# Router statistics from one product per tile, in an adaLN block with gated linear attention and a mixture of experts

## The chip, the cores and the metric

The kernel runs on all 8 cores of one Trainium2 chip, one batch entry to a core; the cores do not talk to each other. The metric is the device time of the slowest core in microseconds (us). Three runs of the kernel before gave a median of 88.01 us (87.94 to 88.22).

## The reference

Each core has 1024 tokens of 128 channels. Its computation, cut to what matters:

```
h = layernorm(x) * (1 + ca) + sa
q, k, v = h Wq, h Wk, h Wv ;  beta = sigmoid(h Wbeta + b)
state_t = state_{t-1} * beta_t + k_t * sum(v_t)      # along the tokens
z = h + (q * state) Wo + b_o
x2 = x + ga * (ln_g * normalized(z) + ln_b)
h2 = layernorm(x2) * (1 + cb) + sb
logits = (normalized(h2) * gamma + beta) Wgate       # 8 experts
w = softmax(logits), all but the largest two set to 0
out = x2 + gb * sum_e w_e * gelu(h2 W1_e) W2_e
```

The router normalizes h2 over its channels once more. So it needs, for every token, the mean and the mean of squares of h2 beside the 8 logits. All data are 32-bit floats.

## The kernel before, in words

The tokens lie in 8 tiles of 128 in three groups: A has 2 tiles, B has 4 and C has 2. Each engine has one queue written out by hand (the lists at lines 375 to 405 for POOL, 510 to 596 for ACT, 892 to 1040 for DVE and 1203 to 1315 for PE), and semaphores join the queues. An engine runs its list strictly in order, so one entry that waits holds up all that stand behind it.

A group passes through these steps. `stats`, `moments`, `add_epsilon` (DVE) and `rstd` (POOL, line 344, a power) give a layernorm's scale; `normalize` applies it token-major, on DVE or ACT; `turn_n1` (PE) transposes it, `modulate_h` (ACT) makes h. PE projects v, beta, k and q from h (line 1051); ACT makes `vsum` and the tanh for beta; DVE does `key_value`, `scan` and `read_state`. `z_from_h` and `z_from_o` (PE, lines 1138 and 1144) add up z in PSUM. DVE takes its statistics (`stats("z")`), centres it (`center_z`, line 667) and makes x2 (`residual_a`, line 677), which needs `rstd("z")` and `add_shift` from POOL. A second layernorm follows, `turn_n2` transposes it into the bank ps2, and ACT reads ps2 three times: `modulate_h2` (h2), `round_h2` (a rounded copy) and `square_h2` (squares of h2 less the mean of its shift). `low_h2` on DVE makes the remainder of the rounding.

`route` (lines 1157 to 1168) does two small products for each tile: h2 by 9 columns (8 gate columns and one of 1/128, which gives the mean), and the squares by one column of 1/128. DVE then does `router_mean`, `router_mean_square`, `router_variance`, `router_epsilon`, POOL a power, and DVE the scaling, the two largest, and the softmax up to `combine`.

The experts: `up` (lines 1180 to 1187) fills one of 3 banks and waits until the gelu of three chunks ago has emptied it. Experts 0 to 3 of group A are one 32-bit product of two instructions; all others are three products of rounded parts. `down` (line 1198) fills one of 2 banks and waits until `add_expert` (DVE, line 811) of two experts ago has been done, and `add_expert(g, 0)` waits for `combine(g)`. The first `down` of each expert waits for `gate_w2` on POOL (line 357). POOL also makes the remainders of W1 (`split_w1`, line 350). `keep_warm` puts products of constants into PE's queue where it would be idle (line 1057): 96 of them in all, up to the end of the second transpose of group A.

Of the kernel before, what the change touches and what calls it, by code (L numbers as in the profile page):

```python
# [13 lines left out]
P = 128  # L14
# [30 lines left out]
def adaln_moe_kernel(nc, x, small, wmod, attn, w1T, w2T, out):  # L45
# [9 lines left out]
    with ExitStack() as ctx:  # L55
# [6 lines left out]
        def sem(name):  # L62
            return ctx.enter_context(nc.semaphore(name))
# [48 lines left out]
        gate_w = sb("gate_w", [P, E + 1])  # L112
        MEAN, MEAN_SQUARE = E, E + 1
        LOGITS = E + 2
        mean_shift = sb("mean_shift", [P, 1])
# [31 lines left out]
        square_cm = sb("square_cm", [P, SEQ])  # L147
# [100 lines left out]
        square_done = sem("square_done")  # L248
# [51 lines left out]
        def over_experts(per_token, g):  # L300
            return per_token[:, g.at_tiles].rearrange("p (t o) -> p t o", o=1).broadcast_to([P, g.tiles, E])

# [26 lines left out]
        def _(pool):  # L329
# [49 lines left out]
            split_w1(4)  # L379
            rstd("1", C)  # L380
            gate_w2(0)
            rstd("2", A)
            gate_w2(1)
            gate_w2(2)
            gate_w2(3)
            gate_w2(4)
            gate_w2(5)
            gate_w2(6)
            gate_w2(7)
            rstd("3", A)  # L390
# [3 lines left out]
            rstd("z", B)  # L394
            add_shift(B)
            rstd("2", B)
            add_shift(C)
            rstd("z", C)
            split_w1(0)
            split_w1(1)  # L400
            split_w1(2)
            split_w1(3)
            rstd("2", C)
            rstd("3", B)
# [4 lines left out]
        def _(act):  # L409
# [80 lines left out]
            def square_h2(g):  # L490
# [18 lines left out]

            repeat_beta()  # L510
            modulate_h(A)
# [12 lines left out]
            round_w1(3)  # L524
            vsum(B)
            beta_root(B)
            normalize("1", C)
            beta(B)
            bias_h(B)
            square_h2(A)  # L530
            modulate_h2(A)
            round_h2(A)
            gelu(A, 0, 0)
            gelu(A, 0, 1)
            gelu(A, 1, 0)
# [3 lines left out]
            exp_root(A)  # L539
            gelu(A, 3, 0)  # L540
            modulate_h(C)
            gelu(A, 3, 1)
            bias_h(C)
            gelu(A, 4, 0)
            gelu(A, 4, 1)
            vsum(C)
            gelu(A, 5, 0)
            gelu(A, 5, 1)
            gelu(A, 6, 0)
            gelu(A, 6, 1)  # L550
            gelu(A, 7, 0)
            beta_root(C)
            gelu(A, 7, 1)
            beta(C)
            normalize("2", B)
            round_h2(B)
            modulate_h2(B)
            square_h2(B)
            gelu(B, 0, 0)
            gelu(B, 0, 1)  # L560
            normalize("2", C)
            gelu(B, 1, 0)
            gelu(B, 1, 1)
            round_h2(C)
            gelu(B, 2, 0)
            exp_root(B)
            gelu(B, 2, 1)
            modulate_h2(C)
            gelu(B, 3, 0)
            gelu(B, 3, 1)  # L570
            square_h2(C)
            gelu(B, 4, 0)
            gelu(B, 4, 1)
            gelu(B, 5, 0)
            gelu(B, 5, 1)
            gelu(B, 6, 0)
            exp_root(C)
            gelu(B, 6, 1)
            gelu(B, 7, 0)
            gelu(B, 7, 1)  # L580
            gelu(C, 0, 0)
# [18 lines left out]
        def _(dve):  # L600
# [87 lines left out]
            def logits_of(g):  # L688
                return ps2[:, 0:g.tiles * LOGITS].rearrange("p (t k) -> p t k", k=LOGITS)

            def router_mean(g):
                dve.wait_ge(logits_ps_done, nth(g))
                nc.vector.tensor_scalar(mean_3[:, g.at_tiles], logits_of(g)[:, :, MEAN], mean_shift[:], None,
                                        ALU.subtract).then_inc(mean_3_done, 1)
# [17 lines left out]
            def scale_logits(g):  # L712
# [3 lines left out]
                nc.vector.tensor_tensor(scaled_logits[:, g.at_tiles], logits_of(g)[:, :, 0:E],  # L716
                                        over_experts(ln_r["3"], g), ALU.mult).then_inc(logits_scaled, 1)
# [161 lines left out]
            def center_gate():  # L879
# [7 lines left out]
                nc.vector.tensor_copy(mean_shift[:], ps2[:, 3 * E:3 * E + 1])  # L887
# [6 lines left out]
            half_beta_bias()  # L894
            fold_gamma()
            silu_gate()
            moments("1", A)
            silu()
            add_epsilon("1", A)
# [21 lines left out]
            moments("1", C)  # L921
            center_gate()
            residual_a(A)
            add_epsilon("1", C)
# [11 lines left out]
            router_variance(A)  # L936
            router_epsilon(A)
            stats("z", B)
            scale_logits(A)
            moments("z", B)  # L940
            bias_logits(A)
            center_z(B)
            sort_logits(A)
            add_epsilon("z", B)
            below_top(A)
            index_top(A)
            exp_denominator(A)
            mark_top(A)
# [3 lines left out]
            residual_a(B)  # L952
            exp_square(A, 0)
            stats("2", B)
            exp_square(A, 1)
            moments("2", B)
            sum_exps(A)
            choose_exps(A)
            add_epsilon("2", B)
            invert_sum(A)  # L960
            combine(A)
            add_expert(A, 0)
# [391 lines left out]
```

## Time and profile before

| | |
|---|---|
| median of 3 runs | 88.01 us |
| the profiled execution's own time | 87.79 us |
| its span, from the first to the last instruction (slowest core) | 85.6 us |
| what lies around the span | 2.2 us |
| spans of the 8 cores | 84.6 to 85.6 us |
| PE busy | 80.6 us, 94% |
| DVE, ACT, POOL busy | 55.0, 42.9, 26.5 us |

The profile is of one execution on its slowest core. Times are counted from the span's start. PE is TensorE, DVE VectorE, ACT ScalarE, POOL GpSimd. The ends of matmuls are modelled and overlap, so the distance between two starts tells more of PE than the duration of one. One 32-bit product on PE is two instructions in the trace; a transpose, or a product of rounded operands, is one.

### The profile page before, as it was taken

Reading aid. Unit: us, or ns where it says so; the run is one execution under the profiler, and the core shown is the slowest. Engines: PE = TensorE matmul, PEld = TensorE weight load, DVE = VectorE, ACT = ScalarE, POOL = GpSimd, SP = SyncE. Lnnn points to the kernel's source line nnn. Section 1 sums busy time; section 2 is a strip of 40 time slices with the busy share of each in tenths; the row PEclk is TensorE's granted clock in tenths of the full one; section 3 lists DMA queues with packets and bytes.
Section 4 is the critical chain, followed back from the end, with each engine's and each line's share of the span. In section 5 each row is a group of like instructions: output and inputs, shape, how many; then the busy total and the mean of one; then the engine's idle time right before and its main releaser. Section 6 shows DMA issues by size and latency. Waiting matters only on the chain.

```text
span 85.6 us, 1859 instructions; the slowest of 8 cores (84.6 to 85.6 us)
## 1 busy us (share of the span) xinstructions
PE 80.6 (94%) x616; PEld 73.8 (86%) x616; DVE 55.0 (64%) x260; ACT 42.9 (50%) x98; POOL 26.5 (31%) x41
## 2 busy tenths in 40 slices
PE   5999999997999998999999999999999999999960
PEld 5998988545999997999899878999998999999950
DVE  0258497869999498979953686599764327252250
ACT  4315649998607797619324999060007252513600
POOL 4030147699979906107944000300000000000000
PEclk9999999999999999999999999999999999999998
DMA  0998995000000000000010000000000000300001
GB/s 17 200 258 202 311 374 184 4 0 0 0 0 0 11 0 0 0 0 0 0 65 8 0 0 0 0 0 0 8 0 0 0 0 0 122 8 0 4 0 61
DMA packets 1737, 3.93 MB, mean 46 GB/s; under 512 B 320, under 2 KB 960, under 8 KB 1472
## 3 DMA queue, kind: packets, MB, share of 16 engines
q1 hardware_dynamic: 1584, 3.81, 14.8%
q8 instruction: 5, 0.08, 0.3%
q14 instruction: 4, 0.03, 0.1%
q10 hardware_dynamic: 144, 0.01, 0.1%
HBM read 3.29 MB, written 0.52 MB: 45 GB/s over the span
## 4 chain that ended last, share of the span: by engine, by line
PE 81%; POOL 7%; issue 4%; DVE 2%; ACT 2%; DVEq 0%; POOLq 0%
PE down_ps L1198 34%; PE up_ps L1184 8%; PE up_ps L1185 8%; PE up_ps L1187 8%; PE down_ps L1057 7%; PE up_ps L1180 4%; POOL r L344 3%; PE ps L1051 2%; PE ps L1166 2%; PE ps L1138 2%; PE ps L1165 2%; PE ps L1144 2%; PE ps L1047 2%; ACT beta_tanh L468 1%; DVE n_tm L627 1%
## 5 line engine op out<-in xcount | busy, mean ns | idle before, releaser
L507 ACT ACTIVATE hidden_cm<-up_ps 128x256 f32<-128x256 f32 (+1 forms) x48 | 21.2, 458 | 25.6 <-PE up_ps L1187 21.1
L1198 PE MATMUL down_ps<-w_gated,hidden_cm 128*128 128x128 f32 x256 | 31.4, 276 | 0.0
L1198 PEld LDWEIGHTS down_ps<-w_gated,hidden_cm 128*128 128x128 f32 x256 | 30.1, 192 | 0.5 <-issue 0.2
L811 DVE SCALAR_TENSOR_TENSOR x_tm<-down_ps,comb_tm,x_tm 128x128 f32<-128x128 f32 x64 | 18.6, 344 | 13.3 <-PE down_ps L1198 12.9
L1184 PE MATMUL up_ps<-h_hi,w_hi 128*128 128x256 f32 (+1 forms) x40 | 14.6, 366 | 0.0
L344 POOL TENSOR_TENSOR r<-ve,minus_half 128x2 f32<-128x2 f32 (+1 forms) x9 | 7.7, 856 | 21.7 <-DVE ve L619 11.9
L1185 PE MATMUL up_ps<-h_hi,w_lo 128*128 128x256 f32 (+1 forms) x40 | 13.1, 327 | 0.0
L1187 PE MATMUL up_ps<-h_lo,w_hi 128*128 128x256 f32 (+1 forms) x40 | 13.1, 327 | 0.0
L1057 PE MATMUL down_ps<-warm 128*128 128x128 bf16 x96 | 9.2, 262 | 1.1 <-DVE warm L872 1.1
L1057 PEld LDWEIGHTS down_ps<-warm 128*128 128x128 bf16 x96 | 8.3, 124 | 1.9 <-DVE warm L872 1.1
L1187 PEld LDWEIGHTS up_ps<-h_lo,w_hi 128*128 128x128 f32 x40 | 7.5, 188 | 0.7
L1184 PEld LDWEIGHTS up_ps<-h_hi,w_hi 128*128 128x128 f32 x40 | 7.6, 189 | 0.6
L1185 PEld LDWEIGHTS up_ps<-h_hi,w_lo 128*128 128x128 f32 x40 | 7.6, 190 | 0.6
L444 ACT ACTIVATE n_tm<-x_tm,nmr,r 128x128 f32<-128x128 f32 x12 | 5.0, 482 | 4.4 <-DVE nmr L635 4.4
L357 POOL TENSOR_TENSOR w_gated<-w,rows 128x256 f32<-128x256 f32 x8 | 6.7, 866 | 0.0
L350 POOL TENSOR_TENSOR w_lo<-w,w_hi 128x256 fp32r<-128x256 f32 x8 | 6.1, 789 | 0.0
L607 DVE BATCH_NORM_STATS2 bn<-x_tm 128x6 f32<-128x128 f32 x16 | 3.7, 281 | 2.8 <-DMA x_tm<-in_x 2.8
L1051 PE MATMUL ps<-h_cm,made_w 128*128 128x512 f32 (+1 forms) x12 | 4.7, 496 | 0.0
L344 POOL TENSOR_TENSOR r_z<-ve_z,minus_half 128x2 f32<-128x2 f32 (+1 forms) x3 | 2.4, 805 | 6.3 <-DVE ve_z L619 6.2
L1180 PE MATMUL up_ps<-h_cm,w 128*128 128x256 f32 x16 | 4.2, 383 | 0.0
L627 DVE TENSOR_SCALAR n_tm<-x_tm,mv,r 128x128 f32<-128x128 f32 x4 | 2.0, 550 | 1.7 <-POOL r L344 1.7
L1047 PE MATMUL ps<-ident,n_tm 128*128 128x128 f32 x14 | 2.5, 280 | 0.6 <-DVE n_tm L627 0.6
(127 smaller groups left out, 101.8 us busy)
## 6 DMA issues: line engine op xcount, KB each, us to landing
w<-in_w1T SPq DMA_DIRECT2D x1, 1024.0 KB, 8.8
w<-in_w2T SPq DMA_DIRECT2D x1, 1024.0 KB, 11.7
attn_in<-in_attn SPq DMA_DIRECT2D x1, 264.0 KB, 4.0
x_tm<-in_x SPq DMA_DIRECT2D x2, 128.0 KB, 5.8
x_tm<-in_x SPq DMA_DIRECT2D x1, 256.0 KB, 4.2
wmod_sb<-in_wmod SPq DMA_DIRECT2D x1, 256.0 KB, 5.4
out<-x_tm SPq DMA_DIRECT2D x2, 128.0 KB, 1.9
out<-x_tm SPq DMA_DIRECT2D x1, 256.0 KB, 2.4
```

The lines of the kernel that those rows point to most:

```text
L344: nc.gpsimd.tensor_tensor(ln_r[ln][:, g.at_tiles], ln_ve[ln][:, g.at_tiles], minus_half[:, 0:g.tiles], ALU.pow).then_inc(r_done[ln], 1)
L350: nc.gpsimd.tensor_tensor(w1_lo[:, of_e], w1[:, of_e], w1_hi[:, of_e].bitcast(F32), ALU.subtract)\
L357: nc.gpsimd.tensor_tensor(w2_gated[:, e], w2[:, e], rows[:, GATE_B:GATE_B + 1, :].broadcast_to([P, 2, P]), ALU.mult)\
L507: nc.scalar.activation(hidden_of(g, e)[:, f], src, ACT.Gelu).then_inc(gelu_done, 1)
L811: ins = nc.vector.scalar_tensor_tensor(out=x2_tm[:, at], in0=down_ps[:, j % DOWN_BANKS, tile(t)], scalar=comb_tm[:, g.first_tile + t, e:e ...
L1051: return nc.tensor.matmul(dst[:, 0:g.n], weights, h_cm[:, g.tok], start=True, stop=True)
L1057: nc.tensor.matmul(down_ps[:, 0, 0:P], warm[:], warm[:], start=True, stop=True)
L1180: nc.tensor.matmul(dst, w1[:, w], h2_cm[:, g.tok], start=True, stop=True).then_inc(up_done, 1)
L1184: nc.tensor.matmul(dst, w1_hi[:, w], h2_hi[:, g.tok], start=True, stop=False)
L1185: nc.tensor.matmul(dst, w1_lo[:, w], h2_hi[:, g.tok], start=False, stop=False)
L1187: nc.tensor.matmul(dst, w1_hi[:, w], h2_lo[:, g.tok], start=False, stop=True).then_inc(up_done, 1)
L1198: ins = nc.tensor.matmul(down_ps[:, j % DOWN_BANKS, tile(t)], hidden_of(g, e)[:, f, tile(t)], w2_gated[:, e, f, :], start=f == 0, stop=f == 1)
```

## The change

The router's two products per tile become one. `square_h2` becomes `center_h2`: ACT writes h2 less its mean shift into a wider tile `routed`, of 137 columns for each token tile (128 of data, 8 gate columns, one of 1/128). `route` multiplies the data by the whole of its own 137 columns. The diagonal of the first 128 columns holds each token's sum of squares, and `router_variance` sums it with the identity as a mask, one `tensor_tensor_reduce` on DVE per tile. A bank of 512 holds three tiles, so the fourth of group B goes into the free half of ps0. `center_gate` writes the gate and mean columns for all 8 tiles. `router_mean` is now a copy. Apart from that all four queues get a new order, and `keep_warm` has 81 products for 96.

```diff
+        ROUTED = P + E + 1
+        GATE, MEAN = slice(P, P + E), P + E
+        ROUTED_PER_BANK = BANK // ROUTED
...
+        routed = sb("routed", [P, TILES, ROUTED])
+        diagonal = sb("diagonal", [P, TILES, P])
+        def routes_of(g):
+            fit = min(g.tiles, ROUTED_PER_BANK)
+            parts = [(g.first_tile, ps2[:, 0:fit * ROUTED].rearrange("p (t k) -> p t k", k=ROUTED))]
+            if fit < g.tiles:
+                parts.append((g.first_tile + fit, ps0[:, BANK // 2:BANK // 2 + (g.tiles - fit) * ROUTED]
+                              .rearrange("p (t k) -> p t k", k=ROUTED)))
...
-                nc.scalar.activation(square_cm[:, g.tok], ps2[:, 0:g.n], ACT.Square, scale=scales[:, 1:2],
-                                     bias=shift_mid[:]).then_inc(square_done, 1)
+                nc.scalar.activation(routed[:, g.at_tiles, 0:P], by_tile(ps2[:, 0:g.n]), ACT.Identity,
+                                     scale=scales[:, 1:2], bias=shift_mid[:]).then_inc(routed_done, 1)
...
-                nc.vector.tensor_tensor(var_3[:, g.at_tiles], minus_square_3[:, g.at_tiles],
-                                        logits_of(g)[:, :, MEAN_SQUARE], ALU.add).then_inc(var_3_done, 1)
+                for tiles, cols in routes_of(g):
+                    for t in range(tiles.start, tiles.stop):
+                        ins = nc.vector.tensor_tensor_reduce(
+                            diagonal[:, t], cols[:, t - tiles.start, 0:P], ident[:], scale=1.0 / P,
+                            scalar=minus_square_3[:, t:t + 1], op0=ALU.mult, op1=ALU.add, accum_out=var_3[:, t:t + 1])
...
-                nc.vector.tensor_tensor(gate_w[:, 0:E], gate_gamma[:], ps2[:, E:2 * E], ALU.subtract)
-                nc.vector.tensor_copy(gate_w[:, MEAN:], mean_w[:, 0:1])
+                nc.vector.tensor_tensor(routed[:, :, GATE], over_tiles(gate_gamma[:]), over_tiles(ps2[:, E:2 * E]),
+                                        ALU.subtract)
+                nc.vector.tensor_copy(routed[:, :, MEAN], mean_w[:, 0:TILES])
...
-                for t in range(g.tiles):
-                    at = tile(g.first_tile + t)
-                    cols = ps2[:, t * LOGITS:(t + 1) * LOGITS]
-                    nc.tensor.matmul(cols[:, 0:E + 1], h2_cm[:, at], gate_w[:], start=True, stop=True)
-                    ins = nc.tensor.matmul(cols[:, MEAN_SQUARE:MEAN_SQUARE + 1], square_cm[:, at], mean_w[:, 0:1],
-                                           start=True, stop=True)
+                for tiles, cols in routes_of(g):
+                    for t in range(tiles.start, tiles.stop):
+                        ins = nc.tensor.matmul(cols[:, t - tiles.start], routed[:, t, 0:P], routed[:, t],
+                                               start=True, stop=True)
```

The queues, as far as the prediction speaks of them (the new order only):

```
POOL  rstd 1A, 1B, zA; add_shift A; split_w1 4; add_shift B; rstd 1C, 2A; split_w1 5,6,7,0,1; gate_w2 0;
      split_w1 2,3; gate_w2 1,2; rstd 3A, zB; gate_w2 3,4; rstd 2B, zC; gate_w2 5,6; add_shift C; gate_w2 7; ...
DVE   ... center_z A; moments 1C; add_epsilon 1C; residual_a A; center_gate; stats 2A ...
      low_h2 A; router_mean, _mean_square, _variance A; stats, moments, add_epsilon zB; router_epsilon A;
      center_z B; scale_logits, bias_logits A; residual_a B; sort A; stats 2B; below, index A; moments 2B;
      mark_top A; add_epsilon 2B; exp_denominator, exp_reciprocal, choose, exp_base A; mean_part 2B;
      key_value C; exp_square A; scan C; exp_square A; read_state C; sum_exps .. combine A; add_expert A0;
      stats zC; add_expert A1; moments, add_epsilon zC; add_expert A2; low_h2 B; add_expert A3, A4;
      center_z C; router_mean, _mean_square, _variance B; add_expert A5 ...
ACT   ... gelu A5,1; gelu A6,0; exp_root A; gelu A6,1; beta_root C; beta C; normalize 2B; gelu A7,0; A7,1;
      modulate_h2 B; round_h2 B; center_h2 B ...
PE    keep_warm 44, modulation_a, keep_warm 3, turn_n1 A, keep_warm 10, project_k, beta, v, q A; modulation_b;
      z_from_h A; keep_warm 5; z_from_o A ... project_k, q B; turn_n2 A; keep_warm 3; z_from_h B; up A0,0; A0,1;
      route A; z_from_o B; turn_n1 C; up A1,0 .. A3,0; project_v C; up A3,1 .. A6,0; project_q C; up A6,1;
      project_beta C; down A0; project_k C; down A1; up A7,0; A7,1; z_from_h C; z_from_o C; turn_n2 B;
      down A2, A3, A4; route B; up B0,0; down A5, A6; up B0,1; down A7; up B1,0; down B0 ...
      the end: up C4,0 .. C7,1; down C4, C5, C6, C7
```

## Rows read from the trace of the kernel before

**Rows 1.** The page: busy time of each engine, and the granted clock in 40 slices.
```profile
PE 80.6 (94%) x616; PEld 73.8 (86%) x616; DVE 55.0 (64%) x260; ACT 42.9 (50%) x98; POOL 26.5 (31%) x41
PEclk9999999999999999999999999999999999999998
```
**Rows 2.** The waits of PE: line, waited for, us in total, times, longest.
```profile
...
PE ps L1051 <- ACT beta_tanh L468: 0.3, 1, 0.3
```
**Rows 3.** The chain of waits: start us, us, what.
```profile
6.63 0.47 PE down_ps L1057 x8
...
19.98 0.44 PE ps L1047 x2
...
23.06 0.23 PE ps L1165 x2
23.29 0.22 PE ps L1166 x2
...
25.40 1.73 PE up_ps L1180 x8
...
29.23 0.12 PE up_ps L1185
...
74.63 1.78 PE down_ps L1198 x16
...
82.70 0.35 DVE x_tm L811
```
**Rows 4.** Timeline of PE at `z_from_o(B)`: start us, us, engine, line, operation.
```profile
23.37 1.14 PE L1144 MATMUL ps<-attn_in,o_cm 128*128 128x128 f32 x8
```
**Rows 5.** Timeline of DVE, 15 to 26 us.
```profile
15.23 0.14 DVE L885 COPY gate_w<-mean_w 128x1 f32<-128x1 f32 x1
...
16.93 0.75 DVE L619 TENSOR_SCALAR ve<-mv 128x2 f32<-128x2 f32 x1
...
18.50 1.43 DVE L627 TENSOR_SCALAR n_tm<-x_tm,mv,r 128x128 f32<-128x128 f32 x2 [0.75 <-POOL r L344]
...
22.33 0.69 DVE L658 TENSOR_TENSOR o_cm<-ps,state_cm 128x512 f32<-128x512 f32 x1
...
24.42 0.16 DVE L704 TENSOR_TENSOR var<-minus_square,ps 128x2 f32<-128x2 f32 x1
...
24.69 0.88 DVE L607 BATCH_NORM_STATS2 bn_z<-ps 128x6 f32<-128x128 f32 x4
```
**Rows 6.** Timeline of DVE, 30 to 53 us.
```profile
30.13 1.13 DVE L677 SCALAR_TENSOR_TENSOR x_tm<-ps,r_z,xb_tm 128x128 f32<-128x128 f32 x4 [1.38 <-POOL xb_tm L371]
...
32.50 0.14 DVE L780 TENSOR_REDUCE exp_sum<-power 128x2 f32<-128x16 f32 x1
...
32.63 0.17 DVE L619 TENSOR_SCALAR ve<-mv 128x4 f32<-128x4 f32 x1
...
33.19 1.32 DVE L811 SCALAR_TENSOR_TENSOR x_tm<-down_ps,comb_tm,x_tm 128x128 f32<-128x128 f32 x4
34.43 0.41 DVE L643 TENSOR_TENSOR kv_cm<-ps,vsum_cm 128x256 f32<-128x256 f32 x1
...
36.10 0.41 DVE L658 TENSOR_TENSOR o_cm<-ps,state_cm 128x256 f32<-128x256 f32 x1
...
46.83 0.37 DVE L728 MAX8 top<-logits 128x8 f32<-128x8 f32 x4
...
51.81 1.13 DVE L811 SCALAR_TENSOR_TENSOR x_tm<-down_ps,comb_tm,x_tm 128x128 f32<-128x128 f32 x4
```
**Rows 7.** Timeline of POOL, 16 to 30 us.
```profile
16.93 0.73 POOL L357 TENSOR_TENSOR w_gated<-w,rows 128x256 f32<-128x256 f32 x1
...
18.43 5.94 POOL L357 TENSOR_TENSOR w_gated<-w,rows 128x256 f32<-128x256 f32 x7
...
27.74 1.01 POOL L344 TENSOR_TENSOR r_z<-ve_z,minus_half 128x4 f32<-128x4 f32 x1
28.71 1.28 POOL L371 TENSOR_TENSOR xb_tm<-x_tm,rows 128x512 f32<-128x512 f32 x1
```

More of the change, by code:

```diff
@@ L301, in over_experts @@
             return per_token[:, g.at_tiles].rearrange("p (t o) -> p t o", o=1).broadcast_to([P, g.tiles, E])
+        def routes_of(g):
[4 more added lines that the diff above has]
+                              .rearrange("p (t k) -> p t k", k=ROUTED)))
+            return [(slice(first, first + cols.shape[1]), cols) for first, cols in parts]
         @block.sync
@@ L524, in _ @@
             round_w1(3)
+            beta_root(B)
             vsum(B)
-            beta_root(B)
+            bias_h(B)
+            beta(B)
             normalize("1", C)
-            beta(B)
-            bias_h(B)
-            square_h2(A)
             modulate_h2(A)
+            center_h2(A)
             round_h2(A)
@@ L951, in _ @@
             exp_base(A)
-            residual_a(B)
+            mean_part("2", B)
+            key_value(C)
             exp_square(A, 0)
-            stats("2", B)
+            scan(C)
             exp_square(A, 1)
-            moments("2", B)
+            read_state(C)
             sum_exps(A)
             choose_exps(A)
-            add_epsilon("2", B)
             invert_sum(A)
@@ L962, in _ @@
             add_expert(A, 0)
+            stats("z", C)
             add_expert(A, 1)
-            key_value(C)
-            mean_part("2", B)
-            scan(C)
+            moments("z", C)
+            add_epsilon("z", C)
             add_expert(A, 2)
-            read_state(C)
+            low_h2(B)
             add_expert(A, 3)
             add_expert(A, 4)
-            stats("z", C)
-            moments("z", C)
-            add_epsilon("z", C)
             center_z(C)
+            router_mean(B)
+            router_mean_square(B)
+            router_variance(B)
             add_expert(A, 5)
-            low_h2(B)
+            router_epsilon(B)
+            residual_a(C)
             add_expert(A, 6)
-            residual_a(C)
-            add_expert(A, 7)
             stats("2", C)
+            scale_logits(B)
             moments("2", C)
             add_epsilon("2", C)
-            router_mean(B)
-            router_mean_square(B)
+            bias_logits(B)
+            add_expert(A, 7)
+            sort_logits(B)
             mean_part("2", C)
-            router_variance(B)
-            router_epsilon(B)
-            scale_logits(B)
-            bias_logits(B)
-            sort_logits(B)
+            index_top(B)
             below_top(B)
-            index_top(B)
             mark_top(B)
@@ L1005, in _ @@
             add_expert(B, 0)
+            add_expert(B, 1)
+            add_expert(B, 2)
+            low_h2(C)
             router_mean(C)
@@ L1234, in _ @@
             z_from_o(B)
-            down(A, 0)
+            turn_n1(C)
             up(A, 1, 0)
@@ L1239, in _ @@
             up(A, 2, 1)
-            down(A, 1)
             up(A, 3, 0)
-            turn_n1(C)
+            project_v(C)
             up(A, 3, 1)
@@ L1249, in _ @@
             up(A, 6, 0)
+            project_q(C)
             up(A, 6, 1)
+            project_beta(C)
+            down(A, 0)
+            project_k(C)
+            down(A, 1)
             up(A, 7, 0)
-            project_q(C)
-            project_beta(C)
             up(A, 7, 1)
-            project_k(C)
+            z_from_h(C)
+            z_from_o(C)
+            turn_n2(B)
             down(A, 2)
             down(A, 3)
-            z_from_h(C)
             down(A, 4)
-            z_from_o(C)
-            turn_n2(B)
+            route(B)
+            up(B, 0, 0)
             down(A, 5)
             down(A, 6)
+            up(B, 0, 1)
             down(A, 7)
-            up(B, 0, 0)
-            up(B, 0, 1)
-            route(B)
+            up(B, 1, 0)
             down(B, 0)
-            up(B, 1, 0)
             up(B, 1, 1)
-            turn_n2(C)
             up(B, 2, 0)
             up(B, 2, 1)
+            down(B, 1)
+            down(B, 2)
+            turn_n2(C)
             up(B, 3, 0)
@@ L1313, in _ @@
             up(C, 7, 1)
+            down(C, 4)
+            down(C, 5)
             down(C, 6)
```

166 lines of the change are left out of this document (81 added, 85 removed).

## The prediction

> **What bounds the kernel now.** I read the page first. PE is busy for 80.6 of 85.6 us, DVE for 55.0, POOL for 26.5, and the granted clock is full (the level of 2.4 GHz) in every slice [rows 1]. Then the waits of PE: behind `turn_n2(A)` there is one, of 0.3 us, for the tanh of C's beta [rows 2]. Then the chain of waits: from `turn_n2(A)` at 19.98, a time I call T, to the last `add_expert` at 82.70 it runs almost only through PE [rows 3]. So the kernel has two halves. Before T a chain of latencies over all engines sets the time, and PE is filled with constants. After T, PE's own 62.7 us set it. An instruction taken from PE behind T is worth its time, unless a new wait of PE eats it. DVE and POOL matter where PE would wait for them.
>
> **The router's products.** Before, a tile has two 32-bit products, four instructions: 0.23 + 0.22 = 0.45 us, or 0.112 an instruction, though they stream only 9 columns or 1 [rows 3]. A `down` of 128 columns costs as much, 1.78 / 16 = 0.111, and a whole `up` of 256 columns 1.73 / 8 = 0.216 [rows 3]. So up to 128 columns something other than the columns sets the price, and above it the columns. 137 stand near 128: 0.111 + 9/128 x 0.105 = 0.118, so 0.24 us a tile (bounds 0.22 and 0.43, the prices at 128 and 256). Eight tiles cost 3.6 us before and 1.9 after: a gain of 1.7 us (bounds 0.2 and 1.8).
> A rule of the Trainium skill speaks against this (TensorE: Matmul & The Clock Gate, section "Back-to-back issue gap"): a product of 1 to 64 columns issues in about 60 cycles, 25 ns, and above that by its columns. By it the 32 old instructions would cost 0.8 us and the 16 new ones, at some 143 cycles, 0.95: a small loss in place of the gain. The row differs from the rule: the narrow instructions take 0.112 us.
>
> **ACT and PSUM.** `center_h2` is the same pass over the same data as `square_h2`. The half bank of ps0 is free when group B uses it, as C's products there stay in columns 0 to 255. Both nothing.
>
> **DVE.** The one small addition for the variance (0.16, at 24.42 [rows 5]) becomes one masked sum over 128 columns per tile. The trace has no such operation. The nearest are four 128-column passes from PSUM in 1.13 us, 0.27 each [rows 6]; the dearest 128-column passes are the two `normalize` in 1.43, 0.72 each, beside a busy POOL [rows 5]. I take 0.3, nearest to the pass from PSUM, and keep 0.26 and 0.75. For A this adds 0.45 us to DVE's list, for B 1.0. The mean as a copy changes nothing.
>
> **Up to T.** Five constants fewer ahead of `turn_n1(A)` (8 took 0.47 us [rows 3]) start it 0.29 earlier. `project_k` now goes ahead of `project_beta` and costs 2 x 0.216 = 0.43, so the beta product comes 0.14 later and DVE's key-value product of A about where it was: nothing (+-0.1). The other missing constants stand where PE would wait for `o_done`, the row products or T; there the constants give way to idle time. Near T, DVE's order matters. `residual_a(A)` no longer stands behind `center_gate`, which could bring up to 0.5 us. Against it: beside a POOL pass of 0.73 us [rows 7] `add_epsilon` on two elements took 0.75 for its usual 0.17 [rows 5, 6]. In the new order `add_epsilon(1C)` stands ahead of `residual_a(A)`, and POOL has `add_shift(B)` there, 1.28 us [rows 7]. The copy in `center_gate` took 0.14 beside a busy POOL with 1 column [rows 5]; with 8 it may be held as `add_epsilon` was, by up to 1.2, ahead of `stats(2A)`; POOL's own wait for T's epsilon then takes back a part. T moves by -0.2 if nothing is held and by +0.4 if both are. I take 0, between the two.
> The Trainium skill (SBUF — State Buffer, section "SBUF: two separate sides") calls the pair of ports that DVE and GpSimd share an exclusive lock, taken by DVE passes with two ports or two SBUF inputs. By it the copy is held and T comes some 0.3 us late. The 0.75 us row agrees with the lock.
>
> **From T to `z_from_o(C)`.** `z_from_o(B)` started at 23.37 [rows 4], though `read_state(B)` had ended at 22.33 + 0.69 = 23.02 [rows 5]; `route(A)` stood before it. With A's route 0.42 shorter it starts at 23.07, held by `read_state`: gain 0.3 of the 0.42.
> DVE then goes a new way. Two masked sums of A from 24.42, to 25.0. `stats`, `moments` and `add_epsilon` of zB, as behind `residual_a(B)` in the trace: 32.80 - 30.13 - 1.13 = 1.5 [rows 6], and the router's epsilon 0.2, to 26.7. POOL has 10 passes since 18.45: seven in 5.94, as in the trace [rows 7], and three by 0.69, to 26.4. So it is free. It makes r3(A), 0.7 as `normalize` waited for such a one at 18.50 [rows 5], and rz(B), 1.01 [rows 7], to 28.6. `add_shift(B)` is long done, so `residual_a(B)` starts at 28.6 instead of 30.13. From there to the end of `add_epsilon(2B)` it was 2.7 [rows 6]; nine small passes of A's sort, indices and marks come in and two squarings go, by under 0.1 each +0.5, so 3.2: 31.8. The power takes 1.0 (the shape of rz(B)): 32.9. Then `mean_part(2B)`, `key_value(C)`, a squaring, the scan, a squaring, `read_state(C)`: before, key-value to the end of read took 36.51 - 34.43 = 2.1 with an `add_expert` of 0.5 in it [rows 6], so 1.75: 34.65. That is 1.9 earlier than before.
> PE comes earlier still. From the start of `z_from_o(B)` to that of `z_from_o(C)` it now has z_from_o(B), 8 instructions (0.9), `turn_n1(C)` (0.2), six whole `up` (2.6), eight split `up` of 3 x 0.12 (2.9), four projections (1.7), two `down` (1.8) and `z_from_h(C)` (0.45), 10.5 us by the prices of [rows 3]: 33.6. It waits 1.1 us for `read_state(C)`. Part of it may be seen sooner, at `project_k(C)`: on ACT, `exp_root(A)` now stands ahead of `beta_root(C)` and waits for A's sort, behind `residual_a(B)`, until 30.9. It is the same microsecond. The 0.3 us of [rows 2] is in it. Net loss 0.8.
>
> **Behind it.** `turn_n2(B)` follows at 35.15. `down(A,2)` comes up at 35.6 and needs `add_expert(A,0)`: from `sum_exps` to it were 33.19 - 32.50 = 0.7 us [rows 6], here 0.6, and the addition 0.6: 35.9, a wait of 0.3. `down(A,3)`, `(A,4)` and `route(B)` are just in time, as an addition takes 0.6 us and a `down` of A 0.89. POOL's gated weights 6 to 8 come between 38.5 and 40.7 and are used from 40.3 on. `down(A,7)` needs `add_expert(A,5)`, behind the four masked sums of B: 42.5, with PE there at 42.8. `down(B,2)` needs `combine(B)` and one addition of 1.13. From the sort of B to that addition were 51.81 - 46.83 = 5.0 [rows 6], of which 0.7 was a wait for ACT and 0.4 `low_h2(C)`, now gone; so 3.9, from 45.6, and 1.1: 50.6, with PE there at 50.1 (+-0.6). From `down(B,3)` on DVE has slack, and eight last `up` of C in a row are paced by gelu to 0.1 us. The last `down` and addition are as before. These waits are 0.9 us; about half hides behind each other and behind gaps that the trace has too (`down` and `up` with their rows come to 0.5 us less than T to the end). I take 0.4.
>
> **Sum.** Routes -0.3 (A) and -6 x 0.21 = -1.25 (B, C); waits +0.8 and +0.4; one constant -0.05; T 0. That is -0.4 us on the profiled execution's 87.79: 85.6 of span, now 85.2, and 2.2 around it, which stay. That execution is 0.2 us below the median of 88.01; from the median -0.4 gives 87.6 us.
>
> **The rivals.** (1) PE keeps nearly the whole gain: the waits don't come, because DVE and POOL reach `read_state(C)` 1 us sooner. For it: the wait is the small difference of two long sums, 11 us each. Against: each step has its row. 1.25 + 0.4 off, and 0.2 at T: 86.2. (2) The new waits eat it all: my sum with T 0.4 late by the held copy. 88.0. (3) It turns slower by the price of a masked sum. The two of A stand in the chain to `read_state(C)`, so each 0.1 us above 0.3 costs 0.2 there; the four of B have 0.3 us of slack ahead of `down(A,7)`, then cost 0.4 per 0.1. From 0.45 us a sum the time is 0.1 to 0.2 above that of before, and at 0.6 it is -0.4 + 0.6 + 0.9 = +1.1: 89.1. For it: the sum over the columns may need a step of its own. Against: 0.27 for such a pass. (4) The narrow products cost PE next to nothing, because a price by columns holds: 32 x 0.216 x 9/256 = 0.2 at most, against 16 x 0.216 x 137/256 = 1.85 for the new ones. PE gets 1.65 us more, the waits fall away: 89.6. Only the 0.112 us of [rows 3] speaks against it, and clearly. The skill's "Back-to-back issue gap" is such a rule.
>
> **How the numbers follow.** 0.3% (0.26 us) is about what a measurement of this kernel can tell from no change. The forecast, 87.6 (own range 87.2 to 87.75): 0.38. Rival (1), with all between it and the forecast: 0.24. Rival (2): 0.20. Rival (3): 0.16. Rival (4): 0.02. So faster 0.62, same 0.20, slower 0.18. The range reaches from 86.4, most of rival (1), to 88.5, the near part of rival (3).
>
> **What would show it.** The lines of `route`: 16 instructions whose starts lie 0.12 apart (wrong at 0.2). PE's waits: about 1 us ahead of `project_k(C)`, `z_from_h(C)` or `z_from_o(C)`, released by DVE or ACT (rival 1: none). `residual_a(B)` at 28 to 29. A masked sum of 0.3 us. T near 20.0, and `center_gate`'s copy short or held. The forecast is wrong if PE waits for under 0.5 us or over 2.5 us in all behind T.

## The result, and the profile after

The changed kernel takes 87.02 us (86.99 to 87.07), beside 87.97 us for the kernel before in the same comparison: a ratio of 0.988, with a 95% interval of 0.984 to 0.992. A second comparison on another occasion gave 87.08 us and 0.992 (0.988 to 0.997). The forecast was 87.6 in a range of 86.4 to 88.5. The sign was right, the size under half of what came: -0.4 forecast, -0.95 measured. In some runs of the later experiments one die (four of the eight cores) or both ran at a lower clock; the times here leave those runs out, four kernels of the later experiments are told by their stretches alone for it, and whatever is read from a profile is from cores at full clock, all of them where I name no core.

The page of the changed kernel, the lines that answer to [rows 1] and the head of the chain of waits:

```profile
span 84.9 us, 1814 instructions; the slowest of 8 cores (84.1 to 84.9 us)
...
PE 79.5 (94%) x585; PEld 71.7 (84%) x585; DVE 57.2 (67%) x274; ACT 43.0 (51%) x98; POOL 26.2 (31%) x41
...
PE 68%; POOL 17%; issue 5%; DVE 4%; ACT 3%; DVEq 0%; POOLq 0%
```

The head of the chain in the kernel before:

```profile
PE 81%; POOL 7%; issue 4%; DVE 2%; ACT 2%; DVEq 0%; POOLq 0%
```

PE has 31 instructions fewer: 15 constants and 16 of the routes. PE's share of the chain fell from 81% to 68%, and POOL, DVE and ACT now carry stretches of it. The chain itself, from POOL's work behind the second statistics of A on (start us, us, what):

```profile
18.96 4.39 POOL w_lo L360 x5
23.35 0.68 POOL w_gated L367
24.03 1.55 POOL w_lo L360 x2
25.58 1.38 POOL w_gated L367 x2
...
27.82 1.02 POOL r_z L354
...
28.93 1.13 DVE x_tm L687 x4
30.05 0.14 DVE top L745 x2
30.20 0.77 DVE bn L617 x4
30.97 0.08 DVE below L750
...
31.08 0.03 ACT exp_tanh L509
...
31.56 0.37 ACT beta_tanh L478
31.94 0.14 issue
32.07 0.67 PE ps L1070 x2
```

The reader is to see a route that never touches PE for 13 us: ten passes of POOL, its power for z of B, `residual_a(B)`, the sort of A, `exp_root(A)`, the tanh for beta of C, and only then PE at `project_k(C)`. PE was busy beside it, and at the end it waited for it: `project_k(C)` starts 0.3 us later than the starts before it would let it. That is one place where the rest of the gain sits.

**One measure for all kernels.** The start of `turn_n2(A)`, called T in the prediction, differs between the cores and runs of a kernel by up to 1.1 us, since input data arrive at different times. From T to the start of the last `add_expert` the cores of a kernel agree within 0.1 us (with one exception, 0.13 us in the product alone). I call this stretch PE's half. Two more are almost as rigid: from `modulate_h(A)` to A's key-value product, and from that product to T. The table is read from the timelines of the cores at full clock:

```
kernel                      modulate_h(A)   key-value   PE's half
                            to key-value    to T
before                      2.34            10.26       62.72
changed                     2.77            10.40       61.67
product alone, old queues   2.34            10.39       62.68
new queues, old router      2.77             9.92       62.93
early copy                  2.77             9.91       61.68
beta first                  2.33            10.40       61.69
early copy and beta first   2.33             9.91       61.69
early copy, ACT's order     2.47             9.92       61.68
   kept, beta first on PE
statistics first            2.34             9.60       62.20
exp_root(A) later           2.77            10.39       61.70
product, no masked sums     2.34            10.39       61.36
masked sums twice           2.77            10.39       63.32
narrow product twice        2.33            10.25       64.50
```

The first two columns leave out cores where another arrival (the data of group B) came in between. So behind T the change brings 62.72 - 61.67 = 1.05 us, and ahead of T it loses 0.43 + 0.14. (From the start of the last `add_expert` to the end of the span it is 2.7 us on the cores of the changed kernel, and 2.7 to 2.9 before.)

The slowest core's start of `turn_n2(A)` went from 19.98 [rows 3] to 20.52. Timeline of PE from there, changed kernel, to be set beside [rows 3] and [rows 4]:

```profile
20.52 0.44 PE L1066 MATMUL ps<-ident,n_tm 128*128 128x128 f32 x2 [0.65 <-DVE n_tm L637]
...
23.04 0.63 PE L1183 MATMUL ps<-routed 128*128 128x137 f32 x4
23.61 1.16 PE L1163 MATMUL ps<-attn_in,o_cm 128*128 128x128 f32 x8
...
34.81 0.71 PE L1163 MATMUL ps<-attn_in,o_cm 128*128 128x128 f32 x4
```

`z_from_o(B)` starts at T + 3.09, as forecast (it was T + 3.39), and `z_from_o(C)` at T + 14.29, forecast T + 14.7.

### The profile page after: what moved, and what is told of

It is laid out like the page before. It is cut to its first block, busy times and chain, and to the rows that moved or that the text cites. A ratio compares the mean times of both kernels' runs of the same rounds, so it can differ in the third digit from the quotient of the medians.

```text
span 84.9 us, 1814 instructions; the slowest of 8 cores (84.1 to 84.9 us)
## 1 busy us (share of the span) xinstructions
PE 79.5 (94%) x585; PEld 71.7 (84%) x585; DVE 57.2 (67%) x274; ACT 43.0 (51%) x98; POOL 26.2 (31%) x41
## 3 DMA queue, kind: packets, MB, share of 16 engines
q1 hardware_dynamic: 1584, 3.81, 14.7%
## 4 chain that ended last, share of the span: by engine, by line
PE 68%; POOL 17%; issue 5%; DVE 4%; ACT 3%; DVEq 0%; POOLq 0%
PE down_ps L1215 33%; POOL w_lo L360 8%; PE up_ps L1201 7%; PE up_ps L1204 7%; PE up_ps L1202 7%; PE down_ps L1076 6%; POOL r L354 3%; POOL w_gated L367 2%; POOL r_z L354 2%; POOL xb_tm L381 2%; PE ps L1183 2%; DVE x_tm L687 1%; ACT beta_tanh L478 1%; DVE bn L617 1%; PE ps L1083 1%
## 5 line engine op out<-in xcount | busy, mean ns | idle before, releaser
L1215 PE MATMUL down_ps<-w_gated,hidden_cm 128*128 128x128 f32 x256 | 30.8, 277 | 0.1
L828 DVE SCALAR_TENSOR_TENSOR x_tm<-down_ps,comb_tm,x_tm 128x128 f32<-128x128 f32 x64 | 18.7, 345 | 10.8 <-PE down_ps L1215 10.4
L1076 PE MATMUL down_ps<-warm 128*128 128x128 bf16 x81 | 8.4, 273 | 1.1 <-DVE warm L889 1.1
L1076 PEld LDWEIGHTS down_ps<-warm 128*128 128x128 bf16 x81 | 7.5, 130 | 1.7 <-DVE warm L889 1.1
L360 POOL TENSOR_TENSOR w_lo<-w,w_hi 128x256 fp32r<-128x256 f32 x8 | 6.7, 868 | 0.0
L367 POOL TENSOR_TENSOR w_gated<-w,rows 128x256 f32<-128x256 f32 x8 | 6.0, 769 | 0.0
L490 ACT ACTIVATE h_cm<-ps,mods,scales 128x256 f32<-128x256 f32 (+1 forms) x3 | 1.9, 636 | 4.6 <-PE ps L1066 4.6
L695 DVE TENSOR_TENSOR h_lo<-h_cm,h_hi 128x256 fp32r<-128x256 f32 (+1 forms) x3 | 1.9, 649 | 2.9 <-ACT h_hi L497 2.9
```

Source lines behind the costliest of these rows:

```text
L360: nc.gpsimd.tensor_tensor(w1_lo[:, of_e], w1[:, of_e], w1_hi[:, of_e].bitcast(F32), ALU.subtract)\
L367: nc.gpsimd.tensor_tensor(w2_gated[:, e], w2[:, e], rows[:, GATE_B:GATE_B + 1, :].broadcast_to([P, 2, P]), ALU.mult)\
L828: ins = nc.vector.scalar_tensor_tensor(out=x2_tm[:, at], in0=down_ps[:, j % DOWN_BANKS, tile(t)], scalar=comb_tm[:, g.first_tile + t, e:e ...
L1076: nc.tensor.matmul(down_ps[:, 0, 0:P], warm[:], warm[:], start=True, stop=True)
L1215: ins = nc.tensor.matmul(down_ps[:, j % DOWN_BANKS, tile(t)], hidden_of(g, e)[:, f, tile(t)], w2_gated[:, e, f, :], start=f == 0, stop=f == 1)
```

## The experiments

**The product alone, and the queues alone.** The change has two parts that can be taken apart: the one product per tile with its masked sums, and the new order of all four queues. Each kernel takes one.

```diff
 # product alone: from the kernel before
-  square_h2, two narrow products, small addition
+  center_h2, route and router_variance of the changed kernel; queues as before
 # queues alone: from the changed kernel
-  center_h2, route, router_variance
+  square_h2, two narrow products, small addition; queues as changed
```

> The one product per tile with the masked sums, but all four queues and the 96 constants of the kernel before. Theory A (the gain is PE's own work, the new orders bring none of it): PE's half gets shorter by the routes, 8 x 0.21 = 1.7 us, less 0.1 where z_from_o(B) waits for read_state(B); the start of turn_n2(A) comes 0 to 0.3 us later by the held copy in center_gate; time 86.6 to 86.9. Theory B (without the new orders the longer list of DVE gives the gain back as waits of PE): 87.4 or more.

Measured: 87.98 us, 1.000 (0.997 to 1.003) of before. PE's half 62.68, against 62.72. Theory B holds and mine fell: of 1.5 us of work taken from PE, nothing was left.

> The new orders of all queues and the 81 constants, with the old router (two narrow products, small addition). Theory A: slower than before by the later turn_n2(A) (0.35 to 0.5 us, all but the part of the held 8-column copy, which this kernel does not have) and the new waits of PE (0.2 to 0.4): 88.1 to 88.7. Theory B (the new orders are what gains): 87.7 or less.

Measured: 87.84 us, 1.001 (0.997 to 1.004). PE's half 62.93, 0.2 longer than before; from the key-value product to T 9.92, 0.34 shorter (it has no wide copy that could be held); from `modulate_h(A)` to that product 0.43 longer. No theory's number fits: the orders alone neither gain nor lose. Each half brings nothing, both together 0.9 us.

Where the product's gain went is in the timeline of PE, product alone, slowest core (T is 20.27):

```profile
23.37 1.16 PE L1163 MATMUL ps<-attn_in,o_cm 128*128 128x128 f32 x8
...
34.66 2.02 PE L1215 MATMUL down_ps<-w_gated,hidden_cm 128*128 128x128 f32 x16 [0.20 <-issue]
...
43.22 1.10 PE L1183 MATMUL ps<-routed 128*128 128x137 f32 x8
44.16 2.02 PE L1215 MATMUL down_ps<-w_gated,hidden_cm 128*128 128x128 f32 x16
...
48.08 0.41 PE L1066 MATMUL ps<-ident,n_tm 128*128 128x128 f32 x2 [0.50 <-issue]
```

Its A route puts `z_from_o(B)` 0.3 us ahead of before. `down(A,2)` and `turn_n2(C)` then wait. The profile names no releaser for these two ("issue"); by the kernel's own list `down(A,2)` needs `add_expert(A,0)`, and `turn_n2(C)` needs B's scaled logits, which stand behind four masked sums. DVE fits this (product alone, same core):

```profile
30.90 1.13 DVE L687 SCALAR_TENSOR_TENSOR x_tm<-ps,r_z,xb_tm 128x128 f32<-128x128 f32 x4 [1.38 <-POOL xb_tm L381]
...
33.95 1.32 DVE L828 SCALAR_TENSOR_TENSOR x_tm<-down_ps,comb_tm,x_tm 128x128 f32<-128x128 f32 x4
...
47.72 0.26 DVE L732 TENSOR_TENSOR scaled_logits<-ps,r 128x24 f32<-128x24 f32 x2 [1.20 <-POOL r L354]
```

`residual_a(B)` is at T + 10.63, in the kernel before at 30.13 [rows 6], which is T + 10.15; `add_expert(A,0)` at T + 13.68, before T + 13.21. Both are 0.5 us late, about what two masked sums and their like add ahead of them.

**Are the masked sums the cause?** The same kernel, product alone, without them.

```diff
-                        ins = nc.vector.tensor_tensor_reduce(diagonal[:, t], ..., accum_out=var_3[:, t:t + 1])
+                ins = nc.vector.tensor_copy(var_3[:, g.at_tiles], minus_square_3[:, g.at_tiles])
```

> The one product per tile in the queues of the kernel before, as in the run with the product alone, but the masked sums left out: the variance is only minus the square of the mean, by one small copy a group (the routing weights it gives are not the reference's). Looked at: PE's half, from the start of turn_n2(A) to the start of the last addition, 62.72 us before and 62.68 with product and masked sums in the old queues. Theory A (the masked sums lengthen DVE's list and so hold down(A,2), turn_n2(C) and what lies between, which ate the product's gain): 61.1 to 61.6. Theory B (the wide product saves PE nothing by itself): 62.4 or more.

Measured: PE's half is 61.36 us on four cores. Theory A. So the product by itself saves 62.72 - 61.36 = 1.36 us, and in the old queues the eight masked sums cost 1.32 of it. `turn_n2(C)` no longer waits. Set side by side, PE's lists in the two kernels drift apart by 0.3 us at `down(A,2)`, by 0.65 at `turn_n2(C)`, and by about 0.1 at two more places. So it is DVE's list that eats the gain of the product alone, though DVE is idle for a third of the span: what counts is what stands ahead of PE's waits.

**What does a narrow product cost PE?** In the kernel before, the product by one column is done twice.

```diff
-                    ins = nc.tensor.matmul(cols[:, MEAN_SQUARE:MEAN_SQUARE + 1], square_cm[:, at], mean_w[:, 0:1], ...
+                    for _ in range(2):
+                        ins = nc.tensor.matmul(cols[:, MEAN_SQUARE:MEAN_SQUARE + 1], square_cm[:, at], mean_w[:, 0:1], ...
```

> The kernel before, with the product of the squares by one column done twice per tile. Theory A (an instruction of 1 column costs PE 0.11 us, the price of 128 columns): PE's half grows by up to 8 x 0.22 = 1.8 us, at least 1.3 where old waits hide some. Theory B (a price by columns): under 0.3 us.

Measured: PE's half 64.50 us on the two cores at full clock, 1.78 more for eight products of one column: 0.222 each, 0.111 an instruction. That excludes rival (4). The 60 cycles for 1 to 64 columns that the prediction took from the Trainium skill (TensorE: Matmul & The Clock Gate, section "Back-to-back issue gap") do not hold here, and the measurement decides. The section gives them for a product by itself; of a stream of weight loads and products it says that both set the distance. That is the case here: the page of the changed kernel counts one weight load (PEld) for each product, 585 of both.

**How much slack do the new queues leave the masked sums?** The changed kernel, each sum done twice.

```diff
+                        nc.vector.tensor_tensor_reduce(diagonal2[:, t], ..., accum_out=var_3_again[:, t:t + 1])
                         ins = nc.vector.tensor_tensor_reduce(diagonal[:, t], ..., accum_out=var_3[:, t:t + 1])
```

> The changed kernel, each masked sum done twice (0.27 us a tile more on DVE, into tiles that nobody reads). Theory A (the two of A stand in the chain to z_from_o(C), the four of B ahead of down(A,7), with little slack): PE's half grows by 0.5 us for A and 0.5 to 0.9 for B, 1.0 to 1.4 in all. Theory B (the new orders leave the masked sums slack): under 0.4 us.

Measured: PE's half 63.3 us on the four cores at full clock, 1.65 more, for 8 x 0.27 = 2.2 us more on DVE. Theory A, and beyond its upper end. Two of its rows, timeline of PE on core 2 (T is 19.54):

```profile
34.37 0.71 PE L1168 MATMUL ps<-attn_in,o_cm 128*128 128x128 f32 x4
...
43.59 1.13 PE L1220 MATMUL down_ps<-w_gated,hidden_cm 128*128 128x128 f32 x8 [0.85 <-issue]
```

`z_from_o(C)` comes at T + 14.83, 0.54 later, for the two sums of A. `down(A,7)` waits 0.85 us by the profile, and PE's list falls back there by 1.08: the four sums of B stand ahead of `add_expert(A,5)`. So rival (3) had the right places and the right slope (0.2 and 0.4 us per 0.1 us a sum give 0.54 and 1.08); the price of a sum was the low one, and the 0.3 us of slack that it gave B's sums was not there. DVE and POOL of the changed kernel show one place where slack went:

```profile
40.38 0.71 DVE L706 SCALAR_TENSOR_TENSOR minus_square<-mean 128x4 f32<-128x4 f32 x1
40.35 0.72 POOL L367 TENSOR_TENSOR w_gated<-w,rows 128x256 f32<-128x256 f32 x1
```

`router_mean_square(B)`, right ahead of B's sums, took 0.71 us and ended with `gate_w2(7)` on POOL. In the product alone, where no wide POOL pass ran beside it, it took 0.16:

```profile
44.62 0.16 DVE L706 SCALAR_TENSOR_TENSOR minus_square<-mean 128x4 f32<-128x4 f32 x1
```

This is a hold of 0.55 us that neither the prediction nor an experiment looked at; what it costs in time is not shown.

**The held copy.** `center_gate`'s copy of 8 mean columns goes to the start of DVE's queue.

```diff
             set_warm()
+            mean_columns()        # waits for POOL's constants, then the copy
             stats("1", A)
...
-                nc.vector.tensor_copy(routed[:, :, MEAN], mean_w[:, 0:TILES])
```

> The changed kernel, with the copy of the 8 mean columns moved from center_gate to the start of DVE's queue, where POOL is idle. Theory A (the copy is held by add_shift(B) on POOL and sets the start of turn_n2(A)): turn_n2(A) starts 0.4 to 0.5 us earlier and the time is 86.5 to 86.6. Theory B (POOL's own list sets it, the hold costs nothing): turn_n2(A) moves by under 0.1, time 87.0.

Measured: 86.60 us (86.15 to 86.79), ratio 0.983 (0.977 to 0.989). Key-value to T went from 10.40 to 9.91 us, 0.49 less, and PE's half stayed at 61.68. Theory A. Timeline of DVE in the changed kernel:

```profile
15.28 0.69 DVE L629 TENSOR_SCALAR ve<-mv 128x2 f32<-128x2 f32 x1
15.88 0.59 DVE L687 SCALAR_TENSOR_TENSOR x_tm<-up_ps,r_z,xb_tm 128x128 f32<-128x128 f32 x2
16.39 0.20 DVE L903 TENSOR_TENSOR routed<-gate_gamma,ps 128x64 f32<-128x64 f32 x1
16.52 0.68 DVE L905 COPY routed<-mean_w 128x8 f32<-128x8 f32 x1
17.11 0.15 DVE L906 COPY gate_bias<-ps 128x8 f32<-128x8 f32 x1
```

and POOL beside it:

```profile
15.21 0.73 POOL L360 TENSOR_TENSOR w_lo<-w,w_hi 128x256 fp32r<-128x256 f32 x1
15.89 1.28 POOL L381 TENSOR_TENSOR xb_tm<-x_tm,rows 128x512 f32<-128x512 f32 x1
```

The copy from SBUF ends when `add_shift(B)` ends, at 17.2; the copy of as many columns from PSUM right behind takes 0.15. `add_epsilon(1C)` was held in the same way, until `split_w1(4)` ended. That agrees with the Trainium skill (SBUF — State Buffer, section "SBUF: two separate sides"), which calls the shared pair of ports an exclusive lock. By that section any GpSimd operation that starts first keeps the pair for its whole length; POOL's power in the last section below did not, and there the measurement decides.

**Beta first.** The projections of A in the old order again, and `repeat_beta` ahead of `modulate_h(A)`.

```diff
-            project_k(A)
             project_beta(A)
             project_v(A)
+            project_k(A)
...
-            modulate_h(A)
             repeat_beta()
+            modulate_h(A)
```

> The changed kernel, with the projections of group A in the old order (beta, v, k, q) and repeat_beta ahead of modulate_h(A) on ACT again. Theory A (project_k ahead of project_beta puts the chain back by its 0.43 us): the key-value product of A and turn_n2(A) come 0.4 us earlier, time 86.6. Theory B (the later start on the slowest core is the arrival of data, not the order): under 0.1 us, 87.0.

Measured: 86.95 us (86.83 to 87.19), 0.989 (0.983 to 0.994), no different from the changed kernel. Yet `modulate_h(A)` to key-value is 2.32 instead of 2.77 us, the 0.45 that theory A expects. On the slowest core a later start of h took it back. Timeline of ACT on that core (5):

```profile
7.46 0.31 ACT L429 ACTIVATE made_w<-attn_in 128x128 f32<-128x128 f32 x1 [3.92 <-DMA attn_in<-in_attn]
7.68 0.55 ACT L462 ACTIVATE h_cm<-up_ps,mods,scales 128x256 f32<-128x256 f32 x1
```

Its transpose had started at 5.86; h stood behind `repeat_beta`, which waited for the attention weights until 7.46. The changed order, h and k first, takes h out of that wait and pays 0.43 us on every core for it.

**The changed kernel once more.** It shares its runs of the kernel before with the next experiment and with the later `exp_root(A)`.

> The changed kernel once more, beside the two below. Time 86.9 to 87.1, PE's half 61.67 us on undisturbed cores, the start of turn_n2(A) 10.40 us after the key-value product of A.

Measured: 87.08 us (87.00 to 88.09), 0.992 (0.988 to 0.997); PE's half 61.69. The intervals of the two occasions overlap. In one core of its profile data came late: h started at 7.37, as late as the latest of the first profile (7.34).

**Both together, in two forms.** The first has the edits of the early copy and of beta first. The second leaves ACT's order as changed and puts beta first on PE alone.

```diff
 PE, second form (ACT keeps modulate_h(A); repeat_beta())
-            project_k(A)
             project_beta(A)
             project_v(A)
+            project_k(A)
```

> The changed kernel with the early copy of the mean columns and beta first in group A, both undone parts of the earlier runs together. Theory A (they stand in one chain ahead of turn_n2(A) and add up, and PE's half is rigid): turn_n2(A) 9.91 us after the key-value product, that product 0.45 us earlier on the mean of the cores, PE's half 61.67, time 86.1. Theory B (the arrival of the data on the slowest core hides the projections' part, as it seemed with beta first alone): 86.5.

Measured: 86.45 us (86.10 to 86.93), 0.983 (0.976 to 0.990). The stretches add up as in theory A (2.33, 9.91, 61.69), the time does not reach 86.1: one of the cores again had h wait for the weights, until 7.49.

> The changed kernel with the early copy of the mean columns and PE's projections of group A in the old order (beta, v, k, q), but modulate_h(A) still ahead of repeat_beta on ACT, so that h does not wait for the attention weights. Theory A (with repeat_beta first, a late arrival of these weights on one core kept the gain of beta first from the slowest core): from the start of modulate_h(A) to the key-value product 2.4 to 2.5 us on the cores whose group B data came in time (2.77 in the changed kernel, 2.33 with repeat_beta first), no core with more than 0.6 us from the transpose to modulate_h(A), turn_n2(A) 9.91 later, PE's half 61.7, time 86.2. Theory B (arrival does not matter, the order of ACT does nothing): 86.6 or more.

Measured: 86.83 us (86.31 to 87.46), 0.987 (0.982 to 0.993). The stretches are 2.47, 9.92 and 61.68, and no core had more than 0.5 us from transpose to h, as theory A has it; the time is again not the 86.2 expected. The mean over the cores of the last addition's start in the profiles is 82.41 for the kernel before, 81.71 and 81.57 for the changed one in its two comparisons, 81.28 with the early copy, 81.10 and 81.02 for these two. The slowest core's arrivals, which move by half a microsecond from run to run, stand above that in the time. So the medians of all three lie below those of the kernel before and of the changed kernel. Their intervals overlap with the changed kernel's, so that they are faster than it rests on the stretches, and which is best can't be told from these runs.

**The statistics of A first.** On top of the early copy and beta first:

```diff
 DVE  center_z(A)
-     moments("1", C); add_epsilon("1", C)
      residual_a(A); center_gate()
+     moments("1", C)
      stats("2", A); moments("2", A); add_epsilon("2", A)
-     mean_part("1", C); normalize("2", A)
+     add_epsilon("1", C); normalize("2", A); mean_part("1", C)
 POOL
-     rstd("1", C); rstd("2", A)
+     rstd("2", A); rstd("1", C)
```

> The changed kernel with what the first runs point to: the copy of the mean columns at the start of DVE's queue, beta first and repeat_beta first in group A, and further residual_a(A) and center_gate ahead of the statistics of C, add_epsilon(1C) behind add_epsilon(2A), rstd(2A) ahead of rstd(1C) on POOL, mean_part(1C) behind normalize(2A). Theory A (PE's half is rigid, so all that turn_n2(A) gains shows): turn_n2(A) 0.8 to 1.3 us earlier against the key-value product's start than in the changed kernel or as early as PE's projections allow, PE's half 61.7, time 85.7 to 86.3. Theory B (what turn_n2(A) gains comes back as waits behind it): PE's half grows by the gain, time 86.5 or more.

Measured: key-value to T 9.60 (0.8 less than the changed kernel), PE's half 62.20 on four cores (0.53 more). Theory B: of what T gains against the early copy, 0.31, all and more comes back behind it, since 0.31 - 0.52 is a loss of 0.2. The trace says why: the chain behind T runs through POOL's ten passes, and they start behind both powers. With `rstd(1C)` now the second, they start at 18.35 on core 2, 8.64 us after its key-value product; in the changed kernel at 18.96, 8.85 after it. T gained 0.8 us, POOL 0.2.

**Is the wait at `project_k(C)` a cost of its own?**

```diff
-            exp_root(A)
             gelu(A, 6, 1)
             beta_root(C)
             beta(C)
+            exp_root(A)
```

> The changed kernel with exp_root(A) behind beta(C) on ACT instead of ahead of gelu(A,6,1). Theory A (PE's wait at project_k(C) and its wait at z_from_o(C) are one wait, both behind residual_a(B)): the wait at project_k(C) goes, the one at z_from_o(C) grows, PE's half 61.6 to 61.7. Theory B (the wait at project_k(C) costs on its own): 61.4 or less. If exp_root is late for DVE, whose exp_denominator(A) stands ahead of key_value(C): up to 61.9.

Measured: 87.14 us, 0.990 (0.984 to 0.995) in two runs; PE's half 61.70 against 61.67. Theory A. Waits of PE (line, what it waited for: us in total, times, longest), changed kernel, core 0:

```profile
PE ps L1070 <- ACT beta_tanh L478: 0.2, 1, 0.2
```

and the kernel with the later root, core 0:

```profile
PE ps L1163 <- DVE o_cm L668: 0.4, 1, 0.4
```

The wait for beta's tanh is gone, and `z_from_o(C)` waits 0.4 us for `read_state(C)` instead: on both cores T is 20.47 and `z_from_o(C)` starts at 34.76 or 34.77.

## Why the prediction was right, and where it was off

**The router's products.** Right in price: group B's eight instructions started at 38.89 and PE took 0.94 us in the chain for them, 0.118 each, as forecast. The saving of 1.36 us in PE's half (product without masked sums) is 0.2 under the 1.55 of the sum.

**The masked sum.** 0.3 forecast, 0.27 measured (starts at 41.13, 41.40, 41.67, 41.95 for B's four). There is a second instruction, as rival (3) feared, but it hides behind the next sum:

```profile
41.13 0.35 DVE L716 CUSTOM_DVE_ANT_0 diagonal<-ps,ident,minus_square 128x128 f32<-128x128 f32 x1
41.40 0.08 DVE L716 DVE_READ_ACCUMULATOR2_ANT var<- 128x1 f32 x1
41.40 0.35 DVE L716 CUSTOM_DVE_ANT_0 diagonal<-ps,ident,minus_square 128x128 f32<-128x128 f32 x1
```

**Up to T.** This step failed: 0 was forecast, 0.54 came on the slowest core. Two terms were mis-sized. The first: five constants fewer were to give back 0.29 of `project_k`'s 0.43. `modulate_h(A)` starts only 0.16 us earlier on the mean of the cores, and 0.03 on the slowest. How much of that the constants gave is not shown, as the arrivals moved too: in that profile A's first data came 0.3 earlier, and the first modulation products (`modulation_a`) ended 0.2 later. Where `turn_n1(A)` does not wait for its rows, it starts 0.44 to 0.56 us after those products before and 0.16 to 0.27 after the change, so there the constants did give most of the 0.29; on three cores before and on two of the changed kernel it waits for its normalized rows, and there they give nothing. The 0.43 stood in full: 2.34 to 2.77. The second: I took the middle between no hold and two holds. Both holds came, 0.5 us each. The copy's hold cost 0.49 in T, and the earlier `residual_a(A)` and the rest of the new order gained 0.35 (9.91 against 10.26), so this part alone made 0.14.

**From T to z_from_o(C).** Right in shape: `z_from_o(B)` at T + 3.09, `residual_a(B)` at T + 8.41 (forecast 8.62), and the waits of PE at `project_k(C)` and `z_from_o(C)` as one, which the run with a later `exp_root(A)` confirmed. Off in size: `read_state(C)` ended at T + 14.23, not 14.67, and PE's list without waits took 10.8 us, not 10.5. The wait is 0.4 us (the row of the later root shows it whole), not 1.1. `z_from_o(C)` comes 0.4 earlier than forecast.

**Behind it.** 0.4 us of net waits was forecast as half of 0.9. `down(A,2)` waits 0.1 to 0.2 us; `down(B,2)` does not wait, because `combine(B)` was done early: `add_expert(B,0)` starts at 49.05, T + 28.5, against a forecast T + 29.5, since I had let A's last addition end at T + 25.6 (it ended at T + 24.9) and the chain to combine take longer than it does.

The mis-sized term behind T is the waits: +1.2 us net were forecast, and about 1.36 - 1.05 = 0.3 came. The prediction called itself wrong if PE waited for under 0.5 us behind T. PE's idle time there is 61.67 - 61.29 = 0.38 us by the profile, and 0.5 to 0.6 by the waits just named; so that sign stands at its edge, and by the profile it is passed.

So the sum was -0.4 behind T and 0 ahead of it; it should have been -1.05 behind it, and +0.35 (mean of the cores) to +0.54 (slowest core) ahead. Two errors of opposite sign made part of each other good. From one profiled execution to the other the time fell by 87.79 - 87.03 = 0.76 us. Of this -1.05 + 0.54 = -0.51 lies up to the last addition's start on the slowest cores, and 0.24 behind it: 2.94 us on that core before, 2.70 after. The other cores had 2.7 to 2.8 before too, so this part is that execution's luck and not the change. The rest of the measured 0.95 is that the execution before lay 0.2 below its median. The time lies just outside the forecast's own range (87.2), between it and rival (1).

**What the prediction did not see.** It took the product's gain as given, and the new orders as what puts it at risk. The runs say the reverse: in the old queues the product gains 0.04 us of PE's half, in the new ones 62.93 - 61.67 = 1.26, so the new orders are what keeps it. I costed the product in the new queues alone, never in the old ones, and still expected -1.1 to -1.4 us of it there once the result was known. Which of the new orders keeps the gain was not taken apart.

## What to carry to other kernels

Where an engine is packed (PE is busy for 61.3 of the 61.7 us behind T), work taken from it must be paid for on the engines that feed it: count the instructions that the change adds ahead of each of its waits, and cost the change in the old order as well, or the gain is put down to the wrong part. Measure stretches between two fixed instructions on all cores: here they agreed within about 0.1 us, where the time of the slowest core moved by half a microsecond and more. A small copy or scalar pass on DVE with all its operands in SBUF can be held for as long as a wide pass that POOL is running (0.5 us in three places of the changed kernel), so put it where POOL is idle.

## What the runs showed of the hardware

A masked sum of 128 columns from PSUM is two instructions on DVE, 0.35 and 0.08 us, at 0.27 us a piece in a row. A 32-bit product costs TensorE 0.22 us at 1 column (the narrow product done twice) and at 128 (`down`), and 0.235 at 137 (0.94 us for B's four), at a granted clock of 1.00.

POOL's power on two elements a partition does not hold DVE as its wide passes do. In the kernel with the statistics first (core 2, and the three others at full clock alike) the two `normalize` passes ran beside it in 0.60 us, and in 1.43 in the kernel before [rows 5]; the tiny `mean_part` after them fell beside a wide pass and took 0.68. In the product alone `router_mean_square(B)` took its 0.16 us (at 44.62, shown above) beside such a power too. And one small pass was not held by a wide one: the copy of one column at 15.23 took 0.14 [rows 5] beside `split_w1(4)`, which ran on POOL from 14.81 for 0.73 us. Why the copy of eight was held and this one not, no run shows. The rows of the statistics first, DVE and then POOL:

```profile
17.74 0.60 DVE L637 TENSOR_SCALAR n_tm<-x_tm,mv,r 128x128 f32<-128x128 f32 x2 [0.75 <-POOL r L354]
18.42 0.68 DVE L645 SCALAR_TENSOR_TENSOR nmr<-mv,r 128x2 f32<-128x2 f32 x1
```

```profile
17.00 1.38 POOL L354 TENSOR_TENSOR r<-ve,minus_half 128x2 f32<-128x2 f32 x2 [0.23 <-DVE ve L629]
18.35 4.39 POOL L360 TENSOR_TENSOR w_lo<-w,w_hi 128x256 fp32r<-128x256 f32 x5
```
